# Attended values computed with tokens on the partitions, and unused matmuls ahead of the routing and the experts

## The chip, the cores and the metric

The kernel runs on one core of one Trainium2 chip. The metric is the device time of one execution in microseconds (us), the median of several runs. A core has TensorE (PE; its weight loads are PEld), VectorE (DVE), ScalarE (ACT), GpSimd (POOL), SyncE (SP, which here only issues transfers) and 16 DMA engines. Each engine works through its own queue in order, and engines wait for one another on semaphores.

## The reference, cut to what matters

Four layers run over `x` (32 batches of 56 tokens, 256 wide) and a context of 1500 rows a batch: linear cross attention, a mixture of eight experts of which each token takes two, softmax cross attention, and a quantised network. The change touches the first layer, and adds idle work in the second.

```python
q = feature_map(q)                      # per head, 16 heads of 16
k = feature_map(k)
kv_summary = einsum('bhsd,bhse->bhde', k, v)
k_sum = k.sum(axis=-2)
z = 1.0 / (einsum('bhld,bhd->bhl', q, k_sum)[..., None] + EPS)
attn = einsum('bhld,bhde->bhle', q, kv_summary) * z
out = attn * gate @ Wo.T                # gate = sigmoid(query @ Wg.T + bg)
```

The denominator `1/z` has one value per token and head, so the 16 columns of a head share it.

## The kernel before

The kernel has four stages one behind the other, each a block with a program per engine: `linear_attention`, `route`, `experts`, `attention_and_network`. A barrier stands between them.

`linear_attention` handles batches in pairs `p` = 0 to 15, since two batches of 56 tokens, padded to 64 (`HALF`), fill 128 rows. `over_pairs` unrolls the first and last pair and loops over the others. A pair has 12 iterations `j` (`JP`), six for each batch (`NJ`), each with 2 x 125 context rows. In each iteration the main chain is: TensorE computes keys (`keys`, two iterations ahead, `ps_k`), ScalarE takes exponentials (`key_exp`, `ek`), VectorE joins them to features (`feature`, `fk`, L612), ScalarE rounds their high half (`feature_high`, L511) and VectorE makes the low half (`feature_low`, L618), and TensorE adds features times context rows to a sum (`key_sums`, `ps_g` or `ps_t`). Matmuls of keys and key sums are split in three (`split_matmul`, L55 to L57). The turned context comes back from memory: VectorE turns squares (L603), SyncE stores them in four transfers (L238) and fetches them turned (L242, `cT_in`), ScalarE makes the high half (`cT_hi`, L486), and the low half `cT_lo` is made by GpSimd (L276) in even iterations and by VectorE (L594) in odd ones. GpSimd also makes the low half of the context's rows (L268).

The small work of a batch is written by hand into this order, by `if j == ...` in each engine's `body`. When a batch's sum is complete, ScalarE copies it (`copy_sums`), TensorE transposes it (`sums_transpose`, L379), ScalarE copies it again, TensorE multiplies by the value weights (`summary`, L387, into `ps_x`), and VectorE's `spread_summary` masks the result to the heads' blocks: `kv` (L625), and `ks` (L626), in which each key sum is spread over the 16 columns of its head. This is at j = 0, 1, 2 for the second batch of the pair before, and at 6, 7, 8 for the first batch. `attend` multiplies by the queries `qT` with features on the partitions: `kv` (L396) and `ks` (L397) are stationary, 64 tokens move, and the results lie in `ps_y`. It runs at j = 11 for a pair's first batch and at j = 2 of the next pair for its second. VectorE's `denominators` (j = 3) adds EPS and takes the reciprocal of half of the 256 columns (L633, L635), `gated` (j = 4) takes the other half (L638) and multiplies twice (L640, L642) to `ag`. TensorE's `project_out` (j = 5, L403) writes to `ps_x`, VectorE's `residual` (j = 6) adds it to `xs` (L647), and TensorE's `sums_transpose` at j = 6 waits for that sum, because it overwrites `ps_x`. The queries of the next tokens are prepared at j = 7 to 10: `norm` (L653), `norm_transpose` (L409), `queries_gates` (L417, into `ps_y`), `query_features`.

`route` computes a small network on each of 16 tiles of tokens (`norm`, gain on VectorE, shift on GpSimd, then transposes L858 and matmuls L866), and then sorts tokens to experts, mostly on VectorE. Its TensorE program first waits for the weights (`w_loaded`). `experts` loops over 21 units of rows; its TensorE program first transposes the biases (L1194) and then waits for gathered rows (L1200). All f32 matmuls are issued by the hardware as two passes, f32r ones as one.

## Time and profile before

| | us |
|---|---|
| median of 3 runs (1536.78 to 1540.77) | 1540.55 |
| the profiled execution | 1540.37 |
| its span, first to last instruction | 1538.6 |
| mean granted TensorE clock | 0.958 |

| Engine | busy us | share | instructions |
|---|---|---|---|
| PE | 1379.9 | 90% | 11215 |
| PEld | 1231.8 | 80% | 11215 |
| DVE | 1267.9 | 82% | 2989 |
| ACT | 987.2 | 64% | 2085 |
| POOL | 676.6 | 44% | 952 |

A share of 90% is an average over stages with different limits. The linear attention ends near 744 us, the routing near 805, the experts near 1110. The granted clock is a share of full speed: 1.00 is the higher of TensorE's two levels (2.4 GHz), 0.50 the lower (1.2 GHz). Matmuls overlap in the records, so the distance between the starts of two matmuls is the time that one costs, not its duration. A wait is listed with the engine that ended it.

### The profile page before, as it was taken

What the parts mean: (1) busy time and instruction counts of PE and PEld (TensorE: products, weight loads), DVE (VectorE), ACT (ScalarE), POOL (GpSimd) and SP (SyncE); (2) the same over time, 40 slices, a digit from 0 to 9 for tenths busy, and PEclk for the clock granted to TensorE, in tenths of its full rate; (3) what the DMA queues carried; (4) which work ended last, traced back from release to release, by engine and by line L of the source; (5) the groups of instructions that cost most, each with busy time, mean ns of one, the idle gap of its engine ahead of it and who ended that gap; (6) DMA issues with size and microseconds to landing.
All of it is one profiled execution on the core that took longest, in us unless ns stands there. A gap on an engine that the chain in (4) does not pass through costs nothing. (4 is left out here: it accounts for less than half of the span.)

```text
span 1538.6 us, 35702 instructions
## 1 busy us (share of the span) xinstructions
PE 1379.9 (90%) x11215; PEld 1231.8 (80%) x11215; DVE 1267.9 (82%) x2989; ACT 987.2 (64%) x2085; POOL 676.6 (44%) x952
## 2 busy tenths in 40 slices
PE   7899999999999999999628999999996799999994
PEld 6899999999999999999518999999994455555552
DVE  5888888888888888898688999999964677777774
ACT  5777888887878888877417777777752333333331
POOL 3355554555455545544344444454423334334321
PEclk9999999999999999999658999999997999999997
DMA  7678777878777777785054766767656799999960
GB/s 168 165 203 221 205 221 203 222 201 222 203 222 205 221 204 220 204 223 139 13 206 149 239 214 219 240 197 244 205 157 157 192 253 256 249 259 259 243 175 10
DMA packets 174679, 308.19 MB, mean 200 GB/s; under 512 B 13556, under 2 KB 123468, under 8 KB 174633
## 3 DMA queue, kind: packets, MB, share of 16 engines
q1 hardware_dynamic: 165369, 292.42, 67.2%
q0 software_dynamic: 3552, 9.70, 3.0%
q10 hardware_dynamic: 5712, 5.51, 1.0%
q8 instruction: 22, 0.36, 0.1%
q14 instruction: 24, 0.20, 0.0%
HBM read 250.96 MB, written 56.62 MB: 200 GB/s over the span
## 5 line engine op out<-in xcount | busy, mean ns | idle before, releaser
L268 POOL TENSOR_TENSOR ctx_lo<-ctx_first,ctx_hi 125x512 fp32r<-125x512 f32 x192 | 238.6, 1243 | 369.3 <-ACT ctx_hi L503 369.3
L55 PE MATMUL ps_k<-wk_hi,cT_hi 128*128 128x256 f32 x768 | 230.0, 299 | 18.1 <-POOL cT_lo L276 13.1
L618 DVE TENSOR_TENSOR fk_lo<-fk,fk_hi 125x512 fp32r<-125x512 f32 x192 | 184.0, 958 | 55.1 <-ACT fk_hi L511 51.8
L56 PE MATMUL ps_k<-wk_lo,cT_hi 128*128 128x256 f32 x768 | 215.1, 280 | 0.0
L57 PE MATMUL ps_k<-wk_hi,cT_lo 128*128 128x256 f32 x768 | 215.1, 280 | 0.0
L511 ACT ACTIVATE fk_hi<-fk 125x512 fp32r<-125x512 f32 x192 | 120.5, 627 | 119.6 <-DVE fk L612 119.6
L1158 POOL CAST wo_hi<-wo 128x256 fp32r<-128x256 f32 x231 | 110.7, 484 | 173.6 <-PE ps_h L57 173.5
L55 PEld LDWEIGHTS ps_k<-wk_hi,cT_hi 128*128 128x128 f32 x768 | 145.8, 190 | 27.7 <-issue 25.3
L1274 ACT ACTIVATE ex_h<-ps_h,bias 128x256 f32<-128x256 f32 x231 | 110.2, 477 | 74.1 <-PE ps_h L57 68.4
L57 PEld LDWEIGHTS ps_k<-wk_hi,cT_lo 128*128 128x128 f32 x768 | 146.0, 190 | 0.0
L56 PEld LDWEIGHTS ps_k<-wk_lo,cT_hi 128*128 128x128 f32 x768 | 145.9, 190 | 0.0
L603 DVE STREAM_TRANSPOSE squares<-ctx_first 128x256 f32<-128x256 f32 x360 | 137.1, 417 | 1.1 <-DMA ctxT<-squares 0.8
L55 PE MATMUL ps_h<-ex_xT_hi,wi_hi 128*128 128x256 f32 x462 | 131.2, 284 | 2.1 <-DVE ex_xT_lo L1297 1.4
L612 DVE SCALAR_TENSOR_TENSOR fk<-ps_k,ek 125x512 f32<-125x512 f32 x192 | 126.0, 656 | 7.6 <-ACT ek L494 7.6
L55 PE MATMUL ps_y<-wo_hi,hT_hi 128*128 128x256 f32 x462 | 131.0, 284 | 0.0
L56 PE MATMUL ps_h<-ex_xT_lo,wi_hi 128*128 128x256 f32 x462 | 130.1, 282 | 0.0
L57 PE MATMUL ps_h<-ex_xT_hi,wi_lo 128*128 128x256 f32 x462 | 130.0, 281 | 0.0
L56 PE MATMUL ps_y<-wo_lo,hT_hi 128*128 128x256 f32 x462 | 128.8, 279 | 0.0
L57 PE MATMUL ps_y<-wo_hi,hT_lo 128*128 128x256 f32 x462 | 128.7, 279 | 0.0
L1302 DVE TENSOR_TENSOR wi_lo<-wi,wi_hi 128x256 fp32r<-128x256 f32 x231 | 126.7, 552 | 0.0
L494 ACT ACTIVATE ek<-ek 125x512 f32<-125x512 f32 x192 | 121.3, 632 | 6.1
L55 PE MATMUL ps_g<-ctx_hi,fk_hi 125*128 125x258 f32 x408 | 116.3, 285 | 7.3 <-DVE fk_lo L618 7.3
(329 smaller groups left out, 4366.0 us busy)
## 6 DMA issues: line engine op xcount, KB each, us to landing
ctxT<-squares SPq DMA_DIRECT2D x240, 192.0 KB, 3.2
cT_in<-ctxT SPq DMA_DIRECT2D x60, 768.0 KB, 4.7
ctx_first<-in_ctx SPq DMA_DIRECT2D x63, 672.0 KB
wi<-in_L_ffn_Wi SPq DMA_DIRECT2D x21, 1408.0 KB, 7.9
wo<-in_L_ffn_Wo SPq DMA_DIRECT2D x21, 1408.0 KB, 9.3
cT_back<-ctxT SPq DMA_DIRECT2D x30, 768.0 KB, 5.9
ctx_second<-in_ctx SPq DMA_DIRECT2D x24, 896.0 KB
c_ctx<-in_ctx SPq DMA_DIRECT2D x24, 896.0 KB
```

What stands on the lines that cost most here:

```text
L55: nc.tensor.matmul(out, lhs[0], rhs[0], start=start, stop=False)
L56: nc.tensor.matmul(out, lhs[0], rhs[1], start=False, stop=False)
L57: return nc.tensor.matmul(out, lhs[1], rhs[0], start=False, stop=stop)
L268: nc.gpsimd.tensor_tensor(mem["ctx_lo"][:, j % 3, :, 0:D], rows(j), mem["ctx_hi"][:, j % 3, :, 0:D], ALU.subtract).then_inc(clo_done, 1)
L494: nc.scalar.activation(ek[:, j % 2], ek[:, j % 2], ACT.Exp, scale=-1.0).then_inc(e_done, 1)
L511: nc.scalar.activation(fk_hi[:, j % 2], fk[:, j % 2], ACT.Copy).then_inc(fhi_done, 1)
L603: last = nc.vector.transpose(squares[u % 2][:, :, c + i, :], ctx_in[u][:, c + i, :].rearrange("p (n s) -> p n s", s=Q))
L612: nc.vector.scalar_tensor_tensor(fk[:, j % 2], k_view(j), 0.0, ek[:, j % 2], ALU.max, ALU.add)\
L618: nc.vector.tensor_tensor(fk_lo[:, j % 2], fk[:, j % 2], fk_hi[:, j % 2], ALU.subtract).then_inc(flo_done, 1)
L1158: nc.gpsimd.tensor_copy(wo_hi[:, j, :], wo[u % 2][:, j, :]).then_inc(wo_hi_done, 1)
L1274: nc.scalar.activation(h[:, bank(par, j), :], ps_h[bank(par, j)][:, 0:UR], ACT.Gelu, bias=bias[par][:, j:j + 1])\
L1302: V.tensor_tensor(wi_lo[:, :, cols], wi[par][:, :, cols], wi_hi[:, :, cols], ALU.subtract)\
```

## The change

`kv` and `ks` become one tile for each half, `kvs[h]`, with 128 value columns and 8 more, one for each head's key sum (`NH` = 8 in each 128 features). `attend` runs once a pair, at j = 2, for both batches: the queries are stationary (64 tokens) and `kvs[h]` moves, so that the results have tokens on the partitions, 64 for each batch. VectorE's `attention` (j = 3) takes the reciprocal of 8 denominators a block instead of 128 and multiplies them in, `turn_attention` (j = 4) transposes the product on TensorE, and `gated` (j = 5) multiplies by the gate. `project_out` moves to j = 6 and to `ps_y`, `residual` to j = 7, and the wait for the residual sum from `sums_transpose` (j = 6) to `queries_gates` (j = 9). The call of `attend` at j = 11 is gone. `route` gets 20 f32 matmuls of 128x128 by 128 columns ahead of its first wait, `experts` 10 of them behind the transpose of the biases; nothing reads their results.

```diff
-        kv = sb("kv", [P, DC, P])
-        ks = sb("ks", [P, DC, P])
+        NH = P // HD
+        kvs = [sb(f"kvs{h}", [P, DC, P + NH]) for h in range(2)]
-        den = sb("den", [P, DC, P])
+        den = sb("den", [P, DC, NH])
+        att = sb("att", [P, DC, P])
+        att_view = ps_y[:, :].rearrange("p (k d) -> p k d", k=DC)[:, :, 0:P + NH]
+        head_cols = mem["head_mask"][:, :].rearrange("p (g e) -> p g e", e=HD)[:, :, 0]
...
-            def attend(b, h, pairs):
-                pe.wait_ge(kv_ready, b + 1)
+            def attend(pairs):
+                pe.wait_ge(kv_ready, pairs * 2)
                 pe.wait_ge(q_ready, pairs)
-                cols = slice(h * HALF, (h + 1) * HALF)
                 for k in range(DC):
-                    nc.tensor.matmul(y_view[:, k, 0, cols], kv[:, k, :], qT[:, k, cols], start=True, stop=True)
-                    last = nc.tensor.matmul(y_view[:, k, 1, cols], ks[:, k, :], qT[:, k, cols], start=True, stop=True)
+                    for h in range(2):
+                        cols = slice(h * HALF, (h + 1) * HALF)
+                        last = nc.tensor.matmul(att_view[cols, k, :], qT[:, k, cols], kvs[h][:, k, :], start=True, stop=True)
                 last.then_inc(att_done, 1)
+
+            def turn_attention(pairs):
+                pe.wait_ge(att_ready, pairs)
+                for k in range(DC):
+                    last = nc.tensor.transpose(ps_y[:, k * P:(k + 1) * P], att[:, k, :], mem["ident"][:, :])
+                last.then_inc(attT_done, 1)
 
             def project_out(pairs):
                 pe.wait_ge(ag_ready, pairs)
                 for k in range(DC):
-                    last = nc.tensor.matmul(ps_x[:, 0:D], ag[:, k, :], mem["woT"][:, k, :], start=k == 0, stop=k == DC - 1)
+                    last = nc.tensor.matmul(ps_y[:, D:2 * D], ag[:, k, :], mem["woT"][:, k, :], start=k == 0, stop=k == DC - 1)
...
                         elif j == 2:
-                            attend(p * 2 - 1, 1, p)
-                        elif j == 5:
+                            attend(p)
+                        elif j == 4:
+                            turn_attention(p)
+                        elif j == 6:
                             project_out(p)
                     if j == NJ:
                         if first:
                             pe.wait_ge(w_copied, 4)
-                        else:
-                            pe.wait_ge(x_ready, p)
                         sums_transpose(p * 2)
...
                     elif j == NJ + 3:
                         if not first:
-                            pe.wait_ge(ag_ready, p)
+                            pe.wait_ge(x_ready, p)
                         queries_gates(p)
-                    elif j == NJ + 5:
-                        attend(p * 2, 0, p + 1)
...
-            def spread_summary(b):
+            def spread_summary(b, h):
                 dve.wait_ge(kv_done, b + 1)
+                to = kvs[h]
+                nc.vector.tensor_tensor(to[:, :, 0:P], ps_x[:, 0:D].rearrange("p (k d) -> p k d", k=DC),
+                                        mem["head_mask"][:, :].unsqueeze(1).to_broadcast([P, DC, P]), ALU.mult)
                 for k in range(DC):
-                    nc.vector.tensor_tensor(kv[:, k, :], ps_x[:, k * P:(k + 1) * P], mem["head_mask"][:, :], ALU.mult)
-                    last = nc.vector.tensor_scalar(ks[:, k, :], mem["head_mask"][:, :], gsum[:, k, D:D + 1], None, ALU.mult)
+                    last = nc.vector.tensor_scalar(to[:, k, P:P + NH], head_cols, gsum[:, k, D:D + 1], None, ALU.mult)
...
-            def denominators(q):
-                dve.wait_ge(att_done, q * 2 + 2)
-                nc.vector.tensor_scalar(den[:, :, :], y_view[:, :, 1, :], ATT_EPS, None, ALU.add).then_inc(att_step, 1)
+            def attention(q):
+                dve.wait_ge(att_done, q + 1)
+                nc.vector.tensor_scalar(den[:, :, :], att_view[:, :, P:P + NH], ATT_EPS, None, ALU.add).then_inc(att_step, 1)
                 dve.wait_ge(att_step, q * ATT_STEPS + 1)
-                nc.vector.reciprocal(den[:, 0, :], den[:, 0, :]).then_inc(att_step, 1)
+                nc.vector.reciprocal(den[:, :, :], den[:, :, :]).then_inc(att_step, 1)
+                dve.wait_ge(att_step, q * ATT_STEPS + 2)
+                nc.vector.tensor_tensor(att[:, :, :].rearrange("p k (g e) -> p k g e", e=HD),
+                                        att_view[:, :, 0:P].rearrange("p k (g e) -> p k g e", e=HD),
+                                        den[:, :, :].unsqueeze(3).to_broadcast([P, DC, NH, HD]), ALU.mult).then_inc(att_ready, 1)
 
             def gated(q):
-                nc.vector.reciprocal(den[:, 1, :], den[:, 1, :]).then_inc(att_step, 1)
-                dve.wait_ge(att_step, q * ATT_STEPS + 3)
-                nc.vector.tensor_tensor(ag[:, :, :], y_view[:, :, 0, :], den[:, :, :], ALU.mult).then_inc(att_step, 1)
-                dve.wait_ge(att_step, q * ATT_STEPS + 4)
-                nc.vector.tensor_tensor(ag[:, :, :], ag[:, :, :], gate[:, :, :], ALU.mult).then_inc(ag_ready, 1)
-                nc.vector.engine_nop().then_inc(att_step, 1)
+                dve.wait_ge(attT_done, q + 1)
+                nc.vector.tensor_tensor(ag[:, :, :], ps_y[:, 0:D].rearrange("p (k d) -> p k d", k=DC), gate[:, :, :], ALU.mult)\
+                    .then_inc(ag_ready, 1)
...
                         if j == 3:
-                            denominators(p - 1)
-                        elif j == 4:
+                            attention(p - 1)
+                        elif j == 5:
                             gated(p - 1)
-                        elif j == NJ:
+                        elif j == NJ + 1:
                             residual(p - 1)
...
         @block.tensor
         def _(pe):
+            for _ in range(20):
+                nc.tensor.matmul(ps_r[:, 0:P], mem["ones"][:, :], mem["ones"][:, :], start=True, stop=True)
             pe.wait_ge(w_loaded, N_W)
...
             nc.tensor.transpose(ps_w[:, 0:E_ * HJ], bi_rows[:, :], mem["ident"][0:E_ * HJ, 0:E_ * HJ]).then_inc(bi_done, 1)
+            for _ in range(10):
+                nc.tensor.matmul(ps_y[1][1][:, 0:P], mem["ones"][:, :], mem["ones"][:, :], start=True, stop=True)
```

## Rows read from the trace of the kernel before

**Rows 1.** Windows: length, busy us (instructions) by engine, clock, DMA share, GB/s.

```profile
104.10:700.00 595.90, 572.93 (x4740) 558.55 (x4739) 525.27 (x1000) 485.86 (x920) 302.67 (x244) 1.00 0.78 212
...
752.10:777.30 25.20, 17.64 (x96) 16.30 (x96) 24.65 (x85) 14.10 (x32) 22.11 (x30) 0.64 0.25 84
812.80:815.60 2.80, 2.74 (x13) 2.74 (x14) 0.18 (x2) 0.99 (x3) 0.40 (x1) 0.50 0.90 177
```

**Rows 2.** Waits of TensorE, 104 to 730 us: total us, times, longest.

```profile
PE ps_k L55 <- POOL cT_lo L276: 12.1, 14, 0.9
PE ps_x L379 <- DVE xs L647: 4.9, 13, 0.4
PE ps_k L55 <- DVE cT_lo L594: 4.2, 14, 0.3
PE ps_t L55 <- DVE fk_lo L618: 3.7, 14, 1.1
```

**Rows 3.** Timeline of TensorE, iterations 2 to 4: start, us, what, [idle before].

```profile
436.25 0.33 PE L396 MATMUL ps_y<-qT,kv 128*128 128x64 f32 x2
...
437.06 0.36 PE L55 MATMUL ps_k<-wk_hi,cT_hi 128*128 128x256 f32 x1
...
439.73 0.28 PE L56 MATMUL ps_t<-ctx_lo,fk_hi 125*128 125x258 f32 x1
439.84 0.28 PE L57 MATMUL ps_t<-ctx_hi,fk_lo 125*128 125x258 f32 x1
440.97 0.38 PE L55 MATMUL ps_k<-wk_hi,cT_hi 128*128 128x256 f32 x1 [0.85 <-POOL cT_lo L276]
441.19 0.28 PE L56 MATMUL ps_k<-wk_lo,cT_hi 128*128 128x256 f32 x1
```

**Rows 4.** Timeline of TensorE: half-width passes (128*64) and full-width ones.

```profile
1292.08 1.06 PE L1652 MATMUL c_ps_s<-ctxT,c_xnT 128*64 128x250 f32 x8
1292.98 2.74 PE L1652 MATMUL c_ps_s<-cT_back,c_xnT 128*64 128x192 f32 x32
```

```profile
454.85 1.05 PE L387 MATMUL ps_x<-wvT,gsumT 128*128 128x128 f32 x8
455.66 0.36 PE L55 MATMUL ps_k<-wk_hi,cT_hi 128*128 128x256 f32 x1
```

**Rows 5.** Groups of VectorE: busy us, mean ns | idle before.

```profile
L626 DVE TENSOR_SCALAR ks<-head_mask,gsum 128x128 f32<-128x128 f32 x64 | 34.9, 545 | 0.0
L625 DVE TENSOR_TENSOR kv<-ps_x,head_mask 128x128 f32<-128x128 f32 x64 | 16.9, 264 | 5.4 <-PE ps_x L387 5.4
...
L635 DVE RECIPROCAL den<-den 128x128 f32<-128x128 f32 x16 | 15.2, 953 | 0.6
...
L926 DVE RECIPROCAL r_rstd<-r_var_eps 128x16 f32<-128x16 f32 x1 | 0.3, 253 | 0.3 <-ACT r_var_eps L884 0.3
```

**Rows 6.** Timeline of ScalarE and GpSimd ahead of TensorE's wait at 440.97.

```profile
436.03 0.63 ACT L511 ACTIVATE fk_hi<-fk 125x512 fp32r<-125x512 f32 x1 [1.87 <-DVE fk L612]
```

```profile
439.57 1.27 POOL L276 TENSOR_TENSOR cT_lo<-cT_in,cT_hi 128x512 fp32r<-128x512 f32 x1
```

**Rows 7.** Timeline of GpSimd and TensorE at the change of pairs.

```profile
424.90 1.28 POOL L276 TENSOR_TENSOR cT_lo<-cT_in,cT_hi 128x512 fp32r<-128x512 f32 x1
```

```profile
426.35 0.36 PE L55 MATMUL ps_k<-wk_hi,cT_hi 128*128 128x256 f32 x1
```

**Rows 8.** Timeline of TensorE: its first matmul in the routing.

```profile
753.75 1.46 PE L858 MATMUL r_ps_t<-ident,r_xn 128*128 128x128 f32 x4 [10.11 <-POOL r_xn L837]
```

**Rows 9.** The turned context: SyncE's issues, page part 6 (last: us to landing), ScalarE.

```profile
427.60 2.47 SPq L238 DMA_DIRECT2D ctxT<-squares  x4
432.72 0.41 SPq L242 DMA_DIRECT2D cT_in<-ctxT  x1
```

```profile
cT_in<-ctxT SPq DMA_DIRECT2D x60, 768.0 KB, 4.7
```

```profile
438.23 0.62 ACT L486 ACTIVATE cT_hi<-cT_in 128x512 fp32r<-128x512 f32 x1
```

More of the change, by code:

```diff
@@ L150, in linear_attention @@
         att_done, att_step, ag_ready = sem("att_done"), sem("att_step"), sem("gated_ready")
+        att_ready, attT_done = sem("att_ready"), sem("attT_done")
         out_done, x_ready = sem("out_done"), sem("x1_ready")
@@ L468, in _ @@
             summary(B - 1)
-            attend(B - 1, 1, NP)
+            attend(NP)
+            turn_attention(NP)
             project_out(NP)
@@ L627, in spread_summary @@
                 last.then_inc(kv_ready, 1)
-            ATT_STEPS = 5
-            def denominators(q):
-                dve.wait_ge(att_done, q * 2 + 2)
-                nc.vector.tensor_scalar(den[:, :, :], y_view[:, :, 1, :], ATT_EPS, None, ALU.add).then_inc(att_step, 1)
+            ATT_STEPS = 2
+            def attention(q):
+                dve.wait_ge(att_done, q + 1)
+                nc.vector.tensor_scalar(den[:, :, :], att_view[:, :, P:P + NH], ATT_EPS, None, ALU.add).then_inc(att_step, 1)
@@ L645, in residual @@
             def residual(q):
                 dve.wait_ge(out_done, q + 1)
-                nc.vector.tensor_tensor(mem["xs"][:, q, :], ps_x[:, 0:D], mem["xs"][:, q, :], ALU.add).then_inc(x_ready, 1)
+                nc.vector.tensor_tensor(mem["xs"][:, q, :], ps_y[:, D:2 * D], mem["xs"][:, q, :], ALU.add).then_inc(x_ready, 1)
                 dve.wait_ge(x_ready, q + 1)
@@ L684, in body @@
                     if j == 2 and not first:
-                        spread_summary(p * 2 - 1)
+                        spread_summary(p * 2 - 1, 1)
                     elif j == NJ + 2:
-                        spread_summary(p * 2)
+                        spread_summary(p * 2, 0)
                     if not (last and j + 1 >= JP):
@@ L730, in _ @@
             over_pairs(dve, body)
-            spread_summary(B - 1)
-            denominators(NP - 1)
+            spread_summary(B - 1, 1)
+            attention(NP - 1)
             gated(NP - 1)
```

## The prediction

> **What bounds the kernel now.** I read the windows first, to find the stage that the change touches and which engine is full there. In the middle of the linear attention (104.1 to 700 us) TensorE is busy 572.93 of 595.90 us at a granted clock of 1.00, against 525.27 for VectorE and 485.86 for ScalarE [rows 1]. That stage is TensorE's: what shortens it is fewer matmul microseconds, or fewer waits of TensorE. The waits come second: in the stage TensorE waits at four places, each once per pair of batches, 24.9 us in all [rows 2]. Third is the timeline around one such wait, to see its real price: matmuls normally start 0.11 us apart (439.73, 439.84), the one that waited starts 1.13 us later, and its successor 0.22 after it. That is 1.12 us lost where 0.85 is listed as idle, so each restart costs 0.27 us beyond its idle [rows 3]. With 55 restarts the waits are worth 24.9 + 55 x 0.27 = 40 us, or 2.88 us in each of the 14 pairs that show them: low half of the turned context from GpSimd 1.13, residual sum 0.65, VectorE's low half of the turned context 0.57, low half of the keys' features 0.53. A pair takes 44 us: by the code it has 350 matmul passes (288 in keys and key sums, 62 in the rest), and the window shows 4740 in 595.9 us [rows 1].
>
> **TensorE's own work in the attention.** Removed: two calls of `attend` a pair, each four matmuls in eight passes of 128 stationary and 64 moving columns, 0.81 us from 436.25 to 437.06 [rows 3]; 1.62 together. Added: one call of eight passes with 64 stationary and 144 moving columns, two halves of the array in turn. Nothing before has just this shape. The nearest from below is the scores' block: eight passes with 64 stationary and 250 moving columns, halves in turn, 0.90 us from 1292.08 to 1292.98, so 0.112 each, and by columns 0.065 for 144, or 0.52 for eight. From above it is eight full-width passes of 128 columns in 0.81 us (454.85 to 455.66), by columns 0.91 [rows 4]. I take 0.60, near the lower end, because that row has the same alternation of halves. The two transposes of `turn_attention` are 0.10 each by the same full-width row, 0.20. So 1.62 - 0.60 - 0.20 = 0.82 us less a pair (0.5 to 0.9); `project_out` only moves.
> A rule speaks against this. The Trainium skill, TensorEngine Tiling (Array Packing), Key Properties, says that changing the tiling mode drains TensorE. The 0.90 us block stands between full-width work and shows no large loss; if each of two changes a pair cost as much as a restart here, the gain would be 15 x 0.54 = 8 us less.
>
> **VectorE's work.** `spread_summary` falls from two multiplications (0.264 each) and two scalings of 128 columns (0.545) [rows 5], 1.62 us, to one multiplication of 256 (two of 0.264 at most) and two scalings of 8 columns, which I price like the 128x16 reciprocal at most (0.25), more likely a third of that each pipelined: 0.6 in all, 1.0 less. It runs twice a pair. The denominators lose two reciprocals of 0.95 each, which become one of 0.25, and one product pass. That takes about 2.2 us out of iterations 3 and 4 and puts 0.4 (the gate) in iteration 5. VectorE becomes about 4 us a pair lighter and is not the bound; what counts is which TensorE wait it feeds.
>
> **Where each wait goes.**
> - Residual sum (0.65): `sums_transpose` at iteration 6 no longer waits; the sum is now wanted at iteration 9 and made at 7. Gone.
> - Features' low half (0.53): it queues on VectorE behind `gated` at iteration 4, which moves out. Gone.
> - VectorE's low context (0.57): it stands behind `spread_summary` at iteration 8, 1.0 us shorter. Gone.
> - GpSimd's low context (1.13): ScalarE stood idle 1.87 us for VectorE's `fk` at 436.03, which itself stood behind `spread_summary`; from there ScalarE's queue, then GpSimd's at 439.57 and its 1.27 us end in TensorE's 440.97 [rows 3, 6]. I take 0.6 off, the shortening that I see in an uncontended `spread_summary`; 0.5 stays.
> - New: iteration 11 loses an `attend` of 0.81 us, but the next keys' operand is ready on GpSimd at 424.90 + 1.28 = 426.18, only 0.17 before TensorE takes it at 426.35 [rows 7]. Up to 0.64 comes back there as a wait. I charge all of it.
> Waits: 0.65 + 0.53 + 0.57 + 0.6 - 0.64 = 1.71 us a pair (0.5 to 2.9).
> New waits: `turn_attention` ends iteration 4 and has `attention` of VectorE's iteration 3 ahead of it; `project_out` (iteration 6) follows `gated` (5); the queries (9) follow the residual (7). Behind each on TensorE's queue stand the next keys, and ScalarE's exponentials behind them. Each has more than one iteration (44/12 = 3.7 us) to be done in, so I cost them at nothing; without that cover each would cost a restart, 0.27 x 15 = 4 us. On VectorE `gated` and the residual wait likewise for matmuls an iteration old. No DMA is issued or moved.
>
> **Tail.** Behind the last batch everything is in sequence: two reciprocals of 0.95 become one of 0.25, and `spread_summary` and the matmuls shorten by some 0.5, while a transpose hand-over adds about 0.5: 1.8 us less (1 to 2.5), from [rows 5].
>
> **Unused matmuls.** Routing: 20 matmuls are 40 passes; a 256-column pass took 0.215 us at the lower clock (13 in 2.80 us [rows 1]), and an f32 pass of 128 columns the same, since 0.81/8 = 0.10 is what a 256-column pass takes at the higher one. So 4 to 8.6 us, put where TensorE idles 10.11 us before 753.75 [rows 8]: hidden, with little to spare if the clock stays low. If it rises, matmuls after 753.75 shorten, but VectorE is busy 24.65 of 25.20 us from 752.10 to 777.30 [rows 1]; gain nothing, price nothing (-0.3 to +0.3). Experts: the first 13 matmuls run at clock 0.50 in 2.80 us [rows 1]; at full clock they would take 1.5. They wait for gathered rows first, in which time the clock may fall again; I give it even odds, and ScalarE sets the pace soon after: 0.3 us (0 to 1.2).
>
> **Sum.** 14 pairs x (0.82 + 1.71) = 35.4; the fifteenth pair 0.8; tail 1.8; experts 0.3: 38.3 us. The profiled execution took 1540.37 us (span 1538.6 and 1.8 around it), within 0.2 of the median 1540.55. 1540.4 - 38.3 = 1502. Its own range by the bounds is 1492 to 1512.
>
> **Rivals.**
> - *A transfer sets the pace of the context's chain.* The store and fetch of the turned context take 432.72 - 427.60 = 5.1 us and 4.7 to landing [rows 9], 9.8 us; ScalarE takes the data at 438.23, 0.8 us after they land at 437.4. With iterations of 3.4 us instead of 3.7 that 0.8 is used up, ScalarE waits for the DMA in order, and both context waits stay. Then 14 x (0.82 + 0.65 + 0.53 - 0.64) = 19 us, tail 1.8: 1519 us. For it: the small margin. Against it: the chain has no closed loop within three iterations. 24%.
> - *Nothing comes back.* All 2.88 us of waits go and no new one arises: 14 x 3.70 = 52, tail and experts 3: 1485 us. For it: VectorE is 4 us lighter and ScalarE is busy only 82%. Against it: TensorE would then never wait, on three engines that work in order, and the margin of 0.17 us at iteration 11. 18%.
> - *Slower: the new hand-over holds TensorE.* The transposes wait at iteration 4 for `attention`; if VectorE, in order behind `fk`, comes to it later than two iterations after `attend`, TensorE loses a whole iteration step, 3.7 us a pair, against 2.5 gained: 15 x 1.2 = 18 us more, 1558 us. It decides once the delay passes 2.5 us. The placement gives it 3 us or more of room. 3%.
> - *The clock in the routing pays.* The mean clock of 0.64 from 752.10 to 777.30 [rows 1] puts 18 us at the lower level, some 14 of them after TensorE's first matmul at 753.75 and before its last; at the higher one they would end 7 us sooner if TensorE set the pace: 1495 us. VectorE's 98% speaks against. The Trainium skill, TensorE: Matmul & The Clock Gate, "Why this matters for your kernels", advises against idle gaps between matmul bursts, and by it alone this part would pay. 3%.
> - *The unused matmuls do not do what they are said to:* the clock is low again when real work comes. Then only the 0.3 us is lost; it lies inside the forecast.
>
> **How the numbers follow.** Forecast 50%, the transfer 24%, nothing comes back 18%, slower 3%, routing 3%, other 2%. The range from 1485 to 1522 holds the first three nearly whole. About 0.3% (4.6 us) is what a measurement can tell from no change: faster 0.96, same 0.02, slower 0.02.
>
> **What would show it.** Windows of 44 us in the stage should hold more than a pair; the wait for `xs` should be absent from TensorE's list, those for `fk_lo` and VectorE's `cT_lo` gone or small, GpSimd's `cT_lo` smaller but at two places a pair. The eight new passes should start about 0.07 us apart. ScalarE waiting for `cT_in` would show the transfer; TensorE waiting for `att` or `ag` the slower case. The routing should have the same length to 0.3 us. I am wrong if VectorE's savings do not reach ScalarE and GpSimd, or if half-width passes run one after the other.

## The result, and the profile after

The changed kernel takes 1527.73 us (median of 4, 1525.46 to 1529.46) against 1540.66 (4 runs): a ratio of 0.992, interval 0.9902 to 0.9937. It is faster, by 12.9 us where 38 were forecast, and above the range's upper end of 1522. The profiled execution took 1529.46 us (span 1527.7).

The stage first. The window of the attention, after (columns as in [rows 1]):

```profile
104.10:700.00 595.90, 566.97 (x4710) 552.06 (x4709) 489.69 (x971) 494.58 (x931) 310.14 (x247) 1.00 0.77 214
```

VectorE is 36 us lighter, as meant. TensorE is 6 us less busy in the same window [rows 1], which says that its saved work became idle time. The waits of TensorE, after, for [rows 2]:

```profile
PE ps_k L55 <- POOL cT_lo L281: 26.3, 39, 1.1
PE ps_k L55 <- DVE fk L622: 3.0, 3, 1.1
```

The waits for the residual sum and for VectorE's two low halves are gone. The one for GpSimd's low context has doubled. With the prediction's own 0.27 us for a restart, 29.3 + 42 x 0.27 = 40.6 us, or 2.9 a pair: as much as before (2.88). By two calls of `attend` in iteration 2, thirteen pairs apart, a pair takes (650.34 - 83.50) / 13 = 43.60 us; before the change it took (656.76 - 82.91) / 13 = 44.14, so a pair is 0.54 us shorter now. TensorE's timeline of a pair shows where it waits, ahead of the keys of iterations 0, 4 and 6, for [rows 3]:

```profile
422.72 0.38 PE L55 MATMUL ps_k<-wk_hi,cT_hi 128*128 128x256 f32 x1 [0.62 <-POOL cT_lo L281]
...
432.72 0.68 PE L402 MATMUL ps_y<-kvs,qT 128*64 128x136 f32 x8
433.34 0.39 PE L55 MATMUL ps_k<-wk_hi,cT_hi 128*128 128x256 f32 x1
...
437.50 0.38 PE L55 MATMUL ps_k<-wk_hi,cT_hi 128*128 128x256 f32 x1 [1.04 <-POOL cT_lo L281]
...
444.07 0.38 PE L55 MATMUL ps_k<-wk_hi,cT_hi 128*128 128x256 f32 x1 [0.41 <-POOL cT_lo L281]
```

The eight new passes cost 433.34 - 432.72 = 0.62 us (the forecast took 0.60, though for 144 columns; they are 136, a slip of mine). The row hides how they run: their starts come in four couples, one pass of each half, 0.007 us apart in a couple and 0.12 to 0.17 from couple to couple. The wait of 0.85 us in iteration 4 [rows 3] is now 1.04. What leads to it, on VectorE, ScalarE and GpSimd, for [rows 6]:

```profile
428.40 1.53 DVE L628 TENSOR_TENSOR fk_lo<-fk,fk_hi 125x512 fp32r<-125x512 f32 x1 [1.07 <-ACT fk_hi L521]
429.86 0.76 DVE L613 STREAM_TRANSPOSE squares<-ctx_first 128x256 f32<-128x256 f32 x2
430.55 0.38 DVE L635 TENSOR_TENSOR kvs<-ps_x,head_mask 128x256 f32<-128x256 f32 x1
430.86 0.64 DVE L638 TENSOR_SCALAR kvs<-head_mask,gsum 128x8 f32<-128x8 f32 x2
431.42 0.68 DVE L622 SCALAR_TENSOR_TENSOR fk<-ps_k,ek 125x512 f32<-125x512 f32 x1
...
435.50 0.74 DVE L628 TENSOR_TENSOR fk_lo<-fk,fk_hi 125x512 fp32r<-125x512 f32 x1
```

```profile
432.13 0.63 ACT L521 ACTIVATE fk_hi<-fk 125x512 fp32r<-125x512 f32 x1 [1.56 <-DVE fk L622]
...
433.81 0.61 ACT L513 ACTIVATE ctx_hi<-ctx_first 125x512 fp32r<-125x512 f32 x1
```

```profile
434.51 1.20 POOL L273 TENSOR_TENSOR ctx_lo<-ctx_first,ctx_hi 125x512 fp32r<-125x512 f32 x1 [3.17 <-ACT ctx_hi L513]
435.66 1.72 POOL L281 TENSOR_TENSOR cT_lo<-cT_in,cT_hi 128x512 fp32r<-128x512 f32 x1
```

Read it upwards from 437.50. GpSimd's operation took 1.72 us where it took 1.27 [rows 6]: VectorE's `fk_lo` now starts 0.16 us ahead of it. Before the change it started behind it (439.88 against 439.57), and it was VectorE's operation that was long:

```profile
439.88 1.52 DVE L618 TENSOR_TENSOR fk_lo<-fk,fk_hi 125x512 fp32r<-125x512 f32 x1
```

Over the whole kernel GpSimd's operation took 1290 ns on average before the change and takes 1420 ns now.

It began late because `ctx_lo` waited for ScalarE, which waited 1.56 us for `fk`, which stood behind the spread (0.87 us, 430.55 to 431.42).

At the ends of the stage the gain stands at: the last pair's `attend` in iteration 2 comes 7.0 us earlier (700.88 to 693.89), first routing matmul 9.7 (753.75 to 744.07), first matmuls of the experts still 9.7 (812.86 to 803.18), end of the span 10.9. The unused matmuls, and what follows them, for [rows 8] and the second row of [rows 1]:

```profile
735.27 6.27 PE L864 MATMUL r_ps_r<-ones 128*128 128x128 f32 x40 [1.24 <-PEq L62]
744.07 0.41 PE L873 MATMUL r_ps_t<-ident,r_xn 128*128 128x128 f32 x2 [2.53 <-POOL r_xn L850]
```

```profile
737.00:739.00 2.00, 2.00 (x13) 2.00 (x13) 1.46 (x9) 0.31 (x2) 0.00 (x0) 0.61 0.57 127
739.00:745.00 6.00, 3.10 (x26) 2.70 (x26) 2.43 (x5) 3.20 (x7) 1.92 (x3) 1.00 0.11 26
745.00:747.00 2.00, 2.00 (x11) 1.62 (x10) 2.00 (x4) 2.00 (x6) 2.00 (x3) 0.59 0.00 0
747.00:755.00 8.00, 8.00 (x41) 7.61 (x41) 7.93 (x19) 5.53 (x14) 6.47 (x8) 0.50 0.00 0
```

The clock rises while they run, stays at 1.00 to about 745, and is at 0.50 again from 747, three us after real work began. Ahead of the experts it goes the same way: the clock is 1.00 from 801 to 803, behind the ten unused matmuls, and 0.57 from 803 to 806, where the first matmuls of the experts start 0.21 us apart, as they did before (13 in 2.80 us [rows 1]).

### The profile page after: what moved, and what is told of

Its sections match the earlier page's. It is cut to its first block and busy times, and to the rows that moved or that the text cites. A ratio compares the mean times of both kernels' runs of the same rounds, so it can differ in the third digit from the quotient of the medians.

```text
span 1527.7 us, 35523 instructions
## 1 busy us (share of the span) xinstructions
PE 1374.4 (90%) x11179; PEld 1225.3 (80%) x11179; DVE 1217.3 (80%) x2941; ACT 990.2 (65%) x2085; POOL 680.1 (45%) x952
## 5 line engine op out<-in xcount | busy, mean ns | idle before, releaser
L273 POOL TENSOR_TENSOR ctx_lo<-ctx_first,ctx_hi 125x512 fp32r<-125x512 f32 x192 | 230.4, 1200 | 344.7 <-ACT ctx_hi L513 344.6
L281 POOL TENSOR_TENSOR cT_lo<-cT_in,cT_hi 128x512 fp32r<-128x512 f32 x90 | 127.8, 1420 | 13.4 <-ACT cT_hi L496 13.4
```

Source lines behind the costliest of these rows:

```text
L273: nc.gpsimd.tensor_tensor(mem["ctx_lo"][:, j % 3, :, 0:D], rows(j), mem["ctx_hi"][:, j % 3, :, 0:D], ALU.subtract).then_inc(clo_done, 1)
L281: nc.gpsimd.tensor_tensor(squared(cT_lo, j), turned_rows(j), squared(cT_hi, j), ALU.subtract).then_inc(lo_done[0], 1)
```

## The experiments

Ratios are to the kernel before, timed beside each variant on the same chip (its median moved between 1537.7 and 1541.8 from one chip to the next, so ratios compare better than times). The changed kernel itself stands at 0.992.

**Which engine sets which half of a pair.** Four probes add work that nothing uses, in one place each.

```diff
 # attend_twice, in attend (iteration 2)
+                for _ in range(2):
 # project_twice, in project_out (iteration 6)
+                for _ in range(2):
 # act_first, behind copy_sums(p - 1, 1) (iteration 0); act_second, behind copy_sums(p, 0) (iteration 6)
+                nc.scalar.activation(act_waste[:, :], mem["woT"][:, :, :].rearrange("p k d -> p (k d)"), ACT.Copy)
```

> The changed kernel with the eight passes of attend issued twice (same result), so that TensorE has about 0.7 us more work a pair in iteration 2, 15 pairs: 10 us. Theory (two halves): from the queries' matmuls (iteration 9) to the keys' matmuls of iteration 4 a pair takes 21.3 us in both kernels, because a chain through ScalarE sets it and TensorE only waits less or more in it; so +0 to 3 us against the changed kernel's 1527.7. Rival (TensorE's work sets the pace everywhere, and the saved work was lost to something else): +8 to 11 us. Rival (transfers of the context set the pace of the whole pair): +0 to 3 us.

> The changed kernel with the four passes of project_out issued twice (same result), 0.87 us more work of TensorE in iteration 6 of 15 pairs: 13 us. Theory (two halves): iterations 4 to 9 are TensorE's, it waits there only 0.4 to 1 us a pair, so +8 to 13 us. Rival (TensorE everywhere): +11 to 13 us. Rival (transfers set the pace of the whole pair): +0 to 4 us.

> The changed kernel with one unused copy of 128x512 on ScalarE (about 0.52 us) added in iteration 0 of 15 pairs, 8 us in all. Theory (two halves): ScalarE is busy without a gap from iteration 11 to 2 and that run is part of the chain, so +5 to 8 us. Rival (TensorE everywhere): +0 to 2 us. Rival (transfers): +0 to 2 us.

> The changed kernel with the same unused copy on ScalarE (about 0.52 us) added in iteration 6 of 15 pairs instead. Theory (two halves): iterations 4 to 9 are TensorE's and ScalarE waits there, so +0 to 3 us, clearly less than in iteration 0. Rival (TensorE everywhere): +0 to 2 us. Rival (ScalarE sets the pace of the whole pair): +5 to 8 us as in iteration 0.

Measured: attend_twice 1527.88 us, 0.9919 (0.9901 to 0.9938): nothing. project_twice 1540.26, 1.0001 (0.9989 to 1.0013): 12.5 us. act_first 1534.84, 0.9956 (0.9940 to 0.9972): 7 us. act_second 1527.54, 0.9914 (0.9898 to 0.9931): nothing. The traces show in which half the added work appears. The first half runs from the keys behind the queries' matmuls (459.67 in the changed kernel) to the keys of iteration 4 (437.50, a pair earlier), the second from there on; each is the mean of twelve pairs in the middle of the stage:

| | first half us | second half us |
|---|---|---|
| before | 21.21 | 22.90 |
| changed | 21.26 | 22.29 |
| attend_twice | 21.34 | 22.17 |
| project_twice | 21.34 | 22.98 |
| act_first | 21.85 | 22.18 |
| act_second | 21.34 | 22.18 |

So ahead of the wait at 437.50 a chain through ScalarE sets the pace and TensorE's work in iteration 2 is free (TensorE's wait of 1.04 us shrinks to 0.61 in attend_twice); behind it TensorE sets it and ScalarE has slack. All of the matmul time that the change saves lies in the first half, 1.62 - 0.62 = 1.00 us a pair, and the first half did not get shorter by it (21.21 to 21.26); the second half even has `turn_attention` more.

**The unused matmuls.** Both loops taken out of the changed kernel:

```diff
-            for _ in range(20):
-                nc.tensor.matmul(ps_r[:, 0:P], mem["ones"][:, :], mem["ones"][:, :], start=True, stop=True)
...
-            for _ in range(10):
-                nc.tensor.matmul(ps_y[1][1][:, 0:P], mem["ones"][:, :], mem["ones"][:, :], start=True, stop=True)
```

> The changed kernel without its two sets of unused matmuls (20 ahead of the routing, 10 ahead of the experts' block); nothing else differs. Both places end as far after the last matmul of the attention as before the change (753.75 and 783.56 before, 744.07 and 773.87 after: 9.7 us each), so my theory is that they bring nothing: 1527 to 1529 us. Rival: the risen clock is worth something that another loss covers; then 2 to 7 us more, 1530 to 1535.

Measured: 1527.62 us, 0.9919 (0.9898 to 0.9941). They bring nothing that can be measured.

**Single links of the chain.** Three edits, each of one link that the timeline offered (load_first is changed likewise for the last pair, which the cut does not show).

```diff
 # load_first, in SyncE's loop
-                    load_next(p, u)
                     store_turned(p, u)
+                    load_next(p, u + 1)        # (p + 1, 0) for u = 3
                     fetch_turned(p, u)
 # squares_first, in VectorE's body
-                        feature_low(p, j + 1)
                         turn_squares(p, j + 3 * UJ)
+                        feature_low(p, j + 1)  # in this order for j == 3 only
 # copies_on_vector, in VectorE's body ahead of feature_low; ScalarE's calls for j 0 and 1 go
+                    if not first and j == 0:
+                        nc.vector.tensor_copy(gsum[:, :, :], g_view(p - 1, 1)[:, :, 0:GW]).then_inc(g_copied, 1)
+                    elif not first and j == 1:
+                        nc.vector.tensor_copy(gsumT[:, :, :], x_view).then_inc(gT_copied, 1)
```

> The changed kernel, with SyncE's loads of context rows issued ahead of the fetch of the turned context instead of behind it. VectorE's transposes of squares wait 18.4 us in the stage, 22 times, for what I read as those loads (before the change 0.7 us, 3 times). Theory A: these waits lie where VectorE has slack and do not set the pace: they vanish from its list, the time stays 1526 to 1529. Theory B: they are where the saved work of VectorE went and stand on the path: 5 to 12 us less, 1515 to 1523.

> The changed kernel; in iteration 3 alone VectorE makes the squares ahead of the features' low half instead of behind it. In the changed kernel that low half and GpSimd's low context of iteration 6 run beside each other (435.50 and 435.66) and GpSimd's takes 1.72 us where it took 1.27 before the change; TensorE waits for it. Theory A, the pair's first half is a chain that ends in GpSimd's operation, and the two engines slow each other: GpSimd's operation back to about 1.3, 0.4 us a pair less, 6 us in all: 1520 to 1524. Theory B, the length of that operation is hidden, or the delayed low half makes TensorE wait in its place: 1527 to 1532.

> The changed kernel; the two copies of the sums in iterations 0 and 1 (sums and turned sums) are made by VectorE, where it waits for ScalarE's high half, instead of by ScalarE. The unused ScalarE copy in iteration 0 cost 7 us and in iteration 6 nothing. Theory A, the first half of a pair is a chain through ScalarE's queue: 0.5 to 1.2 us a pair less, 1511 to 1521. Theory B, the chain goes through VectorE as much as through ScalarE, so what the one saves the other adds: 1525 to 1530. Theory C, the slack is used up by TensorE's own work at once: under 3 us.

All three missed. load_first: 1585.60 us, 1.0303 (1.0281 to 1.0325), slower by far. The squares' waits did vanish (they vanish in light_load below too, at an unchanged pace), so they were waits for these loads, though the profile's list names the store; but the fetch now stood behind a load that waits for GpSimd, and ScalarE's list shows the price:

```profile
ACT cT_hi L500 <- DMA cT_in<-ctxT: 83.7, 50, 2.9
```

squares_first: 1540.78 us, 1.0005 (0.9991 to 1.0018), all of the gain lost. VectorE and GpSimd in iteration 3:

```profile
442.03 0.77 DVE L613 STREAM_TRANSPOSE squares<-ctx_first 128x256 f32<-128x256 f32 x2 [1.29 <-DMA ctxT<-squares]
442.72 1.39 DVE L628 TENSOR_TENSOR fk_lo<-fk,fk_hi 125x512 fp32r<-125x512 f32 x1
```

```profile
440.83 1.26 POOL L281 TENSOR_TENSOR cT_lo<-cT_in,cT_hi 128x512 fp32r<-128x512 f32 x1
```

GpSimd's operation is back at 1.26 us as expected, and the first half did get shorter by about what that gives (21.26 to 20.89 us). But the squares wait for rows, and `fk_lo` and the next features behind them, and the second half grew by 1.2 us (22.29 to 23.51): the context rows arrive just in time, and only behind `fk_lo` is there room for that. copies_on_vector: 1531.67 us, 0.9953 (0.9938 to 0.9968), some 4 us slower. ScalarE's relief is VectorE's load (first half 21.65 us): the chain runs through both.

**The spread behind the features.** The edit for the changed kernel; spread_late_before is the same on the kernel before, spread_late_both makes the exchange in iteration 8 too, spread_copies_late moves ScalarE's `copy_sums` and `copy_sumsT` of iterations 0 and 1 behind `feature_high` in addition.

```diff
-                    if j == 2 and not first:
-                        spread_summary(p * 2 - 1, 1)
                     if not (last and j + 1 >= JP):
                         feature(p, j + 1)
+                    if j == 2 and not first:
+                        spread_summary(p * 2 - 1, 1)
```

> The changed kernel; in iteration 2 VectorE makes the keys' features for iteration 3 ahead of the spread of the summary instead of behind it. In the changed kernel ScalarE waits 1.56 us for these features (432.13), and its queue and GpSimd's end in TensorE's wait at 437.50. Theory, the first half of a pair is a chain in which VectorE, ScalarE and GpSimd wait for each other in turn, and this is its link: the features come 0.87 us sooner, TensorE's wait of 1.04 us goes for the most part, 0.5 to 1.0 us a pair, 1513 to 1521. Rival A: the spread, now 0.6 us later (its end at about 432.1), holds TensorE's attend at 432.72, or another link of the chain is as late: 1526 to 1531. Rival B: TensorE's own work in this half takes back at once what comes free: not below 1525.

> As spread_late, and the same exchange in iteration 8, where the first sample's summary is spread. The theory has the second half of a pair as TensorE's, so this adds nothing there, but the features of iteration 9 stand behind the same spread and lead into the next pair's first half: within 2 us of spread_late, or 2 to 5 us less if that half begins with them. Rival: the transposes of the normed rows, which wait for this spread, come later: 3 to 8 us more than spread_late.

> As spread_late, and ScalarE makes its copies of the sums in iterations 0 and 1 behind the features' high half instead of ahead of the context's. If ScalarE's continuous stretch from 421.35 to 430.5 sets the pace up to iteration 2, the high halves come 0.5 us sooner: up to 0.5 us a pair less than spread_late. If the summary's matmuls or the spread then come too late, as much or more is lost. I expect within 5 us of spread_late, with the sign open.

> The kernel before, with the exchange of spread_late alone in iteration 2. Its first half (from the end of the queries to the keys of iteration 4) lasts as long as in the changed kernel, 21.2 us against 21.3, and ScalarE waits 1.87 us there for the features. By the theory the same link binds it, so the exchange helps here too: 0.5 to 1.2 us a pair, 1523 to 1533. Rival: its half attend at iteration 2 waits for the spread, which is 1.19 us long here, and nothing is won: 1538 to 1542.

Measured: spread_late 1524.55 us, 0.9894 (0.9859 to 0.9930); both 1526.75, 0.9915 (0.9889 to 0.9941); copies late 1525.35, 0.9907 (0.9881 to 0.9932); on the kernel before 1536.05, 0.9964 (0.9951 to 0.9978), 5 us. So the link is real (on the kernel before it is outside the interval of no change), but it brings a third of what was expected. The three variants can't be told apart, and spread_late's interval overlaps that of the changed kernel too: of its four executions two took 1521.3 and two, the profiled one among them, 1527.8 and 1528.8. In that trace the first half fell to 20.31 us a pair, the gain that was expected, and the second rose to 23.15. TensorE's wait in iteration 4 is gone from the timeline of spread_late; in its place stand these, on ScalarE and TensorE:

```profile
432.36 0.63 ACT L496 ACTIVATE cT_hi<-cT_in 128x512 fp32r<-128x512 f32 x1 [0.35 <-DMA cT_in<-ctxT]
```

```profile
442.24 0.38 PE L55 MATMUL ps_k<-wk_hi,cT_hi 128*128 128x256 f32 x1 [1.35 <-DVE fk L622]
```

ScalarE waits for the fetch of the turned context (11.1 us in the stage, 14 times), and TensorE in iteration 6 for the features that it needs there (the expectations below call the place iteration 7, after the features).

**Rows, or the round trip of the turned context?** Loads and fetch are made lighter; the times are those of kernels that leave data out.

```diff
 # light_load, light_load_spread_late: load_rows, from the second pair on, brings 28 rows, not 112
-                sp.dma_start(dst[0:DMA_ROWS, c, :], rows_[0:DMA_ROWS, ...
+                sp.dma_start(dst[0:n, c, :], rows_[0:n, ...
 # light_fetch_spread_late: fetch_turned too (GpSimd zeroes cT_in in the first pair)
-                sp.dma_start(cT_in[u % 2][:, :, :, :] ...
+                sp.dma_start(cT_in[u % 2][0:32] ...
```

> The changed kernel, but SyncE's loads of context rows bring 28 of their 112 first rows (a quarter) from the third load on; the other partitions keep old rows, so the result is not the reference's. All instructions, waits and their order stay; each load moves some 250 KB instead of 750. Theory T, transfers set the pace of the changed kernel together with the chain of VectorE, ScalarE and GpSimd: 5 to 15 us less, 1512 to 1522. Theory C, the chain alone sets it and the transfers come into question only once it is shortened: the squares' waits vanish, the time stays within 3 us, 1524 to 1530.

> spread_late with the same light loads (a quarter of the rows, not the reference's result). In spread_late TensorE's wait after the spread is gone, but ScalarE now waits 11.1 us for the turned context's fetch, VectorE 14.3 for the rows, and TensorE 18.0 in iteration 7, once a pair, for features that stand behind them. If the transfers took the gain of spread_late, this gives it back: 7 to 14 us less than spread_late, 1511 to 1518. If the wait of iteration 7 comes from the engines' order and not from transfers, it stays, and the time is within 3 us of spread_late, 1522 to 1528.

> As light_load_spread_late (a quarter of the context rows), and the fetch of the turned context brings 32 of 128 partitions; the others hold zeros or old rows, so the result is not the reference's. In light_load_spread_late ScalarE still waits 15.1 us in the stage for this fetch (1.04 at 430.38), 10.5 us after its store began, and TensorE 12.3 in iteration 7 behind it. Theory R, the round trip of store and fetch is the second limit, right behind the chain through the spread: both waits go, 6 to 12 us less, 1511 to 1517. Theory Q, the queues of the engines hold the same place anyway: within 3 us, 1520 to 1526.

Measured: light_load 1529.68 us, 0.9930 (0.9911 to 0.9950); light_load_spread_late 1522.82, 0.9885 (0.9859 to 0.9911); light_fetch_spread_late 1511.47, 0.9838 (0.9820 to 0.9856). The rows are not it, in either kernel. The fetch is the second limit: lightened, it brings another 7 us (0.9885 to 0.9838), and ScalarE's wait for it is gone from the list; TensorE's wait of about 0.9 us for features in iteration 6 stays, so theory R held by half. What is left there, in its timeline of TensorE:

```profile
434.25 0.38 PE L55 MATMUL ps_k<-wk_hi,cT_hi 128*128 128x256 f32 x1 [0.87 <-DVE fk L625]
```

GpSimd's low half for these keys, 1.73 us long beside VectorE's `fk_lo`, ends only 0.13 us before that (432.39 + 1.73 = 434.12), so either of the two would hold them.

**Both limits at once.** VectorE turns the squares in the time in which it waits for ScalarE anyway (1.07 us at 428.40 above).

```diff
+                    if j in (1, 11):           # gap3: (1, 7, 11)
+                        turn_squares(p, j + 3 * UJ)
                         feature_low(p, j + 1)
```

> The changed kernel; in iterations 1 and 11 VectorE makes the squares (0.76 us) ahead of the features' low half, in the time in which it waits 1.07 and 0.70 us for ScalarE's high half (428.40 and 422.01). Everything of VectorE behind it comes up to 0.7 us sooner: the spread and the features for iteration 3, and the store of the turned squares that iteration 11 ends. Theory, the chain runs through these: 0.4 to 0.8 us a pair less, 1516 to 1522. Rival, the slack is there but the next link holds: 1525 to 1530.

> spread_late together with gap_squares: the chain through the spread is 0.87 us shorter, and the store whose fetch ScalarE then waits for starts up to 1 us sooner. If both limits are as told, the two edits do together what neither does alone: 8 to 14 us less than the changed kernel, 1513 to 1520. If a third limit is close, 1520 to 1525.

> As gap_squares_spread, and the same in iteration 7, in the second half, where VectorE waits 0.68 us for ScalarE's high half (448.37 in spread_late) and TensorE sets the pace. I expect nothing from it: within 2 us of gap_squares_spread. A gain of more would speak against the second half being TensorE's.

Measured: gap_squares 1526.60 us, 0.9929 (0.9905 to 0.9952), nothing, against the theory's 5 to 11; gap_squares_spread 1502.56, **0.9769** (0.9753 to 0.9785), 35 us below the kernel before and some 23 below the changed one; with iteration 7 as well 1503.02, 0.9776 (0.9760 to 0.9793), the same. More than expected, and far more than the two edits bring alone (0 and 4 us). The store of the turned squares and its fetch in spread_late, on SyncE:

```profile
422.49 2.48 SPq L243 DMA_DIRECT2D ctxT<-squares  x4
427.60 0.41 SPq L247 DMA_DIRECT2D cT_in<-ctxT  x1
```

and VectorE, SyncE and ScalarE in gap_squares_spread:

```profile
407.92 0.65 DVE L622 SCALAR_TENSOR_TENSOR fk<-ps_k,ek 125x512 f32<-125x512 f32 x1
408.50 0.75 DVE L613 STREAM_TRANSPOSE squares<-ctx_first 128x256 f32<-128x256 f32 x2
409.27 1.12 DVE L628 TENSOR_TENSOR fk_lo<-fk,fk_hi 125x512 fp32r<-125x512 f32 x1
```

```profile
409.43 2.68 SPq L243 DMA_DIRECT2D ctxT<-squares  x4
415.04 0.41 SPq L247 DMA_DIRECT2D cT_in<-ctxT  x1
```

```profile
420.39 0.61 ACT L496 ACTIVATE cT_hi<-cT_in 128x512 fp32r<-128x512 f32 x1
```

The store starts 1.5 us after `fk` (407.92 to 409.43). In spread_late this `fk` was at 419.16 and the store at 422.49, 3.3 us. So ScalarE takes the fetched tile at 420.39 without a wait. TensorE's list and window for gap_squares_spread:

```profile
PE ps_k L55 <- POOL cT_lo L281: 8.9, 15, 0.6
```

```profile
104.10:700.00 595.90, 584.45 (x4876) 571.41 (x4874) 522.05 (x994) 516.92 (x965) 309.47 (x254) 1.00 0.78 218
```

One wait a pair is left, and TensorE is busy for 98% of the stage. From one pair's queries to the next (401.72 to 443.73) it is 42.01 us. The halves of a pair in the same measure as above (thirteen pairs for gap_squares_spread):

| | first half us | second half us |
|---|---|---|
| before | 21.21 | 22.90 |
| changed | 21.26 | 22.29 |
| spread_late | 20.31 | 23.15 |
| light_fetch_spread_late | 20.15 | 22.57 |
| gap_squares | 21.33 | 22.17 |
| gap_squares_spread | 20.15 | 21.83 |

Each edit alone leaves one half as it was or longer; together both fall. A third thing went with it: in gap_squares_spread GpSimd's low half takes 1294 ns on average in the stage, against 1422 in the changed kernel and 1362 in light_fetch_spread_late, so VectorE's `fk_lo` and GpSimd's operation no longer fall on each other there. With TensorE this full, the matmul time that the change saved should now count; no run repeated attend_twice on this kernel to show it.

## Why the prediction was wrong

The step that failed is the first one: "That stage is TensorE's: what shortens it is fewer matmul microseconds, or fewer waits of TensorE." It holds for the second half of a pair only. In the first half, where both calls of `attend` stood and where GpSimd's wait lies, a chain of VectorE, ScalarE and GpSimd sets the pace: it moves with ScalarE's work (act_first), with the order on VectorE (spread_late) and with the length of GpSimd's operation (squares_first), and not with TensorE's work (attend_twice). Sorted by halves, the forecast took 1.62 - 0.60 + 0.60 - 0.64 = 0.98 us a pair out of the first half and 0.65 + 0.57 + 0.53 - 0.20 = 1.55 out of the second. The traces show 0.05 more in the first and 0.6 less in the second.

- *TensorE's work, 0.82 us less a pair*: right as a size (0.62 for the eight passes, 0.13 for the two transposes, 440.43 to 440.56), wrong as time. It was summed as if TensorE set the pace where `attend` stands. attend_twice shows that it does not.
- *The residual sum, the features' low half, VectorE's low context*: right, the first gone and the others gone or rare. They stood in TensorE's own part, and this is where the gain came from; in the pair shown, the part from the keys of iteration 4 to the end of the queries fell from 22.9 us (440.97 to 463.9) to 22.2 (437.50 to 459.7). That is half of the 1.55, because GpSimd's wait at 444.07, 0.41 + 0.27, came new into this half.
- *GpSimd's low context, "I take 0.6 off"*: this step failed too. The spread did get shorter, but from 1.19 to 0.87 us here, 0.3 and not 0.6. The two scalings of 8 columns, priced at 0.25 each at most, take 0.37 on average, and 0.56 for both from start to start (430.86 to 431.42). GpSimd's operation got longer by 0.45, and the wait grew. Two further places a pair (422.72 and 444.07) came beside it.
- *New waits, "up to 0.64 comes back" at the change of pairs*: right, 0.62 at 422.72, though its restart of 0.27 was left out. The one at 444.07 was not foreseen.
- Together: work 0.82 and waits 1.71 forecast, 2.53 a pair; 0.54 measured. Times 14 that is 28 us, where 25 to 27 are missing in all.
- *The range*: the forecast's own bounds (work 0.5 to 0.9, waits 0.5 to 2.9) give 14 to 53 us over 14 pairs, so some 1484 to 1525 and not the 1492 to 1512 that it names for them; the result lies above these too.
- *Tail 1.8 and the fifteenth pair 0.8*: 2.7 measured for the two (9.7 - 7.0), right. *Experts 0.3*: 0; the clock had fallen again when the first matmuls came. *Routing*: 0, right, at VectorE's pace: from the first routing matmul to the first of the experts it is 59.11 us before and after. The Trainium skill, TensorE: Matmul & The Clock Gate, "Why this matters for your kernels", advises against idle gaps between bursts of matmuls. The clock did rise for a while, and no_unused shows that it was worth nothing here. From there to the end another 1.2 us differ that I can't place.
- *The rival of the transfer* (1519, 24%) named the store and fetch and their margin of 0.8 us. It was not what held the changed kernel (ScalarE waits for it 3 times in the stage, 0.7 us in all), but it was the next limit, as spread_late and light_fetch_spread_late show. "Nothing comes back" (1485) did not come even with both edits (1502.56). The slower rival and the one of the clock did not come either: TensorE never waits for `att` or `ag` in the stage.
- *Changing the tiling mode.* The Trainium skill, TensorEngine Tiling (Array Packing), Key Properties, says that changing the mode drains TensorE. In the trace the step into the new passes is 0.21 us (432.51 to 432.72) and the one out of them also 0.21 (433.13 to 433.34), where full-width passes of 256 columns start 0.11 to 0.12 apart. So a drain can cost some 0.1 us at most at each of the two changes, less than the 0.27 each that the prediction weighed, and it lies where TensorE's time is free.

What stays open: what light_fetch_spread_late lacks against gap_squares_spread (0.9838 to 0.9769) lies wholly in the second half (22.57 to 21.83 us; the first is 20.15 in both). Whether the gaps of VectorE that gap_squares fills bring it, or GpSimd's operation that is no longer stretched, was not isolated. And how often each of the three alternating patterns of waits comes in a run of the changed kernel was not followed through.

## What to carry to other kernels

A stage in which one engine is 96% busy can still have parts that another chain sets: add unused work at one place of the loop and see if the time moves, before counting saved work as time. Where engines work in order and feed each other, ask of every wait what the waiting engine could do meanwhile. Squares put into VectorE's gaps cost nothing here (gap_squares); the same squares put ahead of `fk_lo` in iteration 3, where they had to wait for rows, cost 13 us (squares_first). And when one limit's removal brings a third of its wait, measure each part of the loop by itself and look for the next limit right behind it: here two edits brought nothing and at most some 4 us alone, 23 together.

## What the runs showed of the hardware

- VectorE's `fk_lo` and GpSimd's `cT_lo`, both f32 subtractions of two tiles of 512 columns, hold each other up, and in the rows shown the one that starts later pays. `cT_lo` on GpSimd takes 1.27 us when it starts first and 1.72 behind `fk_lo`; `fk_lo` on VectorE takes 0.69 with GpSimd idle (432.79) and 1.53 behind GpSimd's (428.40 above, behind 428.09):

```profile
428.09 1.30 POOL L281 TENSOR_TENSOR cT_lo<-cT_in,cT_hi 128x512 fp32r<-128x512 f32 x1
```

```profile
432.79 0.69 DVE L628 TENSOR_TENSOR fk_lo<-fk,fk_hi 125x512 fp32r<-125x512 f32 x1
```

- Passes of 64 stationary and 136 moving columns, the two halves in turn, start in couples 0.007 us apart, and the couples follow each other in 0.12 us (0.17 behind the first) at the granted clock of 1.00. That is the rate by columns of full-width passes (272 columns in 0.12 us a couple, 258 in 0.12 us for a full-width pass), so side by side the two halves ran no faster here; the last couple costs 0.21, up to the next full-width pass.
- Forty unused passes brought the clock from 0.50 (735 to 737) over 0.61 (737 to 739) to 1.00. It fell to 0.59 in 745 to 747 and 0.50 after, though TensorE is listed as busy in all of these two windows.
